# Three whole weight slots and wider weight packets in an expert layer

### Which function is being tuned?

```python
h = layer_norm(patches(x)) @ W + b          # 960 tokens, 1024 -> 512, normed again
h = h + attention(layernorm(h))             # 16 heads of 32, causal, 15 tokens a row
t = layernorm(h)                            # the input of the expert layer
scores = softmax(t @ gate_w.T); topk_w, topk_i = top_k(scores, 6)      # of 64 experts
buf = up to 64 tokens of each expert
g = einsum('ech,ehi->eci', buf, w_gate)     # w_gate, w_up: 64 x 512 x 352
u = einsum('ech,ehi->eci', buf, w_up)
y = einsum('eci,eih->ech', silu(g) * u, w_down)                        # w_down: 64 x 352 x 512
out = h + weighted_sum(y) + silu(t @ sw_gate) * (t @ sw_up) @ sw_down  # a shared expert
```

### What does the change do?

The host lays the two experts of a pair side by side, so that each partition's share of a piece is one contiguous run: 11264 bytes of gate, 11264 of up, 8192 of down, and 4096 of the last 96 rows of down (`w_rest`). A pair is then 4 transfers and not 7. The third slot is made whole (gate and up over `H`, which grows to hold them, down and rest in weight memory of the dense stage; the buffer `spare` goes), and pairs take the three slots in rotation. A transfer waits for the product of three pairs before, and again for the third transfer before it. SyncE's and TensorE's expert turns are written out and no longer loops. In the last round the shared expert's down products and its store come ahead of the down products and stores of pairs 30 and 31.

```diff
         def piece(sp, i, k, pair):
-            gate, up, down, rest = wslot[i]
-            if k < 4:
-                w, src, h = ((gate, w_gate), (up, w_up))[k // 2] + (k % 2,)
-                to, of = w[h], src[bass.ds(2 * pair + h, 1)].rearrange("e (p c) i -> p (e c) i", p=P)
-            elif k < 6:
-                to = down[k - 4]
-                of = w_down[bass.ds(2 * pair + k - 4, 1), 0:FULL * P, :].rearrange("e (c p) n -> p (e c) n", p=P)
-            else:
-                to = rest[0:I - FULL * P]
-                of = w_down[bass.ds(2 * pair, 2), FULL * P:I, :].rearrange("e p n -> p e n")
-            sp.dma_start(to, of).then_inc(w_in[i][k], 16)
+            n = P if k < 3 else I - FULL * P
+            src = (w_gate, w_up, w_down, w_rest)[k][pair * n:pair * n + n, :]
+            sp.dma_start(wslot[i][k][0:n], src).then_inc(w_in[i][k], 16)
...
+        def landed(eng, k, pair):
+            eng.wait_ge(w_in[pair % SLOTS][k], 16 * (pair // SLOTS) + 16)
...
-            load_again(sp, 0, gate_and_up, 3, 1, freed_by=0)
-            load_again(sp, 1, gate_and_up, 4, 1, freed_by=1)
-            load_again(sp, 0, down, 3, 1, freed_by=0)
-            load_again(sp, 0, gate_and_up, 5, 2)
-            load_again(sp, 1, down, 4, 1, freed_by=1)
-            with sp.Fori(0, EPAIRS // 2 - 3) as j:
-                load_again(sp, 1, gate_and_up, 2 * j + 6, j + 2)
-                load_again(sp, 0, down, 2 * j + 5, j + 2)
-                load_again(sp, 0, gate_and_up, 2 * j + 7, j + 3)
-                load_again(sp, 1, down, 2 * j + 6, j + 2)
-            load_again(sp, 0, down, EPAIRS - 1, EPAIRS // 2 - 1)
+            def gate_and_up(pair):
+                done(sp, g_mm, pair - SLOTS)
+                if pair > SLOTS:
+                    landed(sp, 1, pair - 1)
+                piece(sp, pair % SLOTS, 0, pair)
+                done(sp, u_mm, pair - SLOTS)
+                if pair > SLOTS + 1:
+                    landed(sp, 2, pair - 2)
+                piece(sp, pair % SLOTS, 1, pair)
+
+            def down(pair):
+                done(sp, y_mm, pair - SLOTS)
+                if pair > SLOTS:
+                    landed(sp, 3, pair - 1)
+                piece(sp, pair % SLOTS, 2, pair)
+                if pair + 1 < EPAIRS:
+                    landed(sp, 0, pair + 1)
+                piece(sp, pair % SLOTS, 3, pair)
+
+            gate_and_up(SLOTS)
+            for pair in range(SLOTS + 1, EPAIRS):
+                gate_and_up(pair)
+                down(pair - 1)
+            down(EPAIRS - 1)
...
             def expert_turn(q, pair, r, more):
                 first = isinstance(pair, int) and r == 0
-                shared = q == ROUND - 1 and not first
-                if shared:
+                last = isinstance(pair, int) and r == ROUNDS - 1
+                shared = not first and q >= (2 if last else ROUND - 1)
+                if shared and not (last and q == 3):
                     add_shared(r, pair)
...
-            with pe.Fori(1, ROUNDS - 1) as r:
-                for q in range(ROUND):
-                    expert_turn(q, ROUND * r + q, r)
-            for q in range(ROUND):
-                expert_turn(q, EPAIRS - ROUND + q, ROUNDS - 1)
+            for p in range(EPAIRS - 2):
+                expert_turn(p % ROUND, p, p // ROUND)
+            p, t = EPAIRS - 2, ROUNDS - 1
+            gate_up(3, p + 1)
+            inner(2, p)
+            s_inner(t, 1)
+            s_down(t, 0)
+            s_down(t, 1)
+            inner(3, p + 1)
+            down(2, p)
+            down(3, p + 1)
```

More of the change, by code:

```diff
@@ L39, in build @@
 def build(nc, x, x_cols, w_tok, b_tok, gb1, g2, b2, wq_t, wk_t, wv_t, wo_t, gamma, beta, gate_t,
-          w_gate, w_up, w_down, sw_gate, sw_up, sw_down, out):
+          w_gate, w_up, w_down, w_rest, sw_gate, sw_up, sw_down, out):
     TOK, IN = x.shape
@@ L46, in build @@
     HEADS = HID // D
-    E, _, I = w_gate.shape
+    E, I = gate_t.shape[1], w_gate.shape[1] // (2 * KH)
     IC = [(c * P, min(P, I - c * P)) for c in range(-(-I // P))]
@@ L93, in build @@
         score_bank = [bank[4], bank[5], bank[6], bank[1]]
-        h_mem = sb("H", [P, TILES * HID])
-        H = h_mem[0:TILE, :].rearrange("p (t n) -> p t n", t=TILES)
+        SLOT_GU = 2 * KH * I
+        h_mem = sb("H", [P, 2 * SLOT_GU])
+        assert 2 * SLOT_GU >= TILES * HID
+        H = h_mem[0:TILE, 0:TILES * HID].rearrange("p (t n) -> p t n", t=TILES)
         X2T = sb("X2T", [P, KH, TOK])
@@ L105, in slot_of @@
         def slot_of(gate, up, down, rest):
[L108 to L111, removed]
+            return gate, up, down, rest
         def ring_slot(t):
[L114 to L117, removed]
+            d = 2 * FULL * HID
+            return slot_of(t[:, WD:WD + GU], t[:, WD + GU:WD + 2 * GU], t[:, 0:d], t[:, d:WD])
         RING = 2 * GU + WD
@@ L140, in build @@
         ring1 = sb("ring1", [P, RING])
-        spare = sb("spare", [P, KH * I])
         work_words = {0: 0, 2: 0}
@@ L187, in build @@
         work_words[2] = KI * TILE + IN + HID
-        third_rest = carve(2, 2 * HID)
         xgT = [carve(2, KH * P).rearrange("p (c q) -> p c q", c=KH) for _ in range(2)]
@@ L193, in build @@
         xg = [carve(2, ROW) for _ in range(ROUND)]
-        gu, d = KH * I, FULL * HID
         wo_at = KI * HID + 3 * KH * HID
         sw_end = KH * SI
[L199 to L202, removed]
+        assert 2 * FULL * HID <= KH * HID and sw_end + 2 * HID <= KI * HID
+        third = slot_of(h_mem[:, 0:GU], h_mem[:, GU:2 * GU], wmem[:, wo_at:wo_at + 2 * FULL * HID],
+                        wmem[:, sw_end:sw_end + 2 * HID])
         wslot = [ring_slot(ring0), ring_slot(ring1), third]
@@ L314, in build @@
         h_out = sem("h_out")
-        PIECES = 7
+        PIECES = 4
+        SLOTS = 3
         w_in = [[sem(f"w_in{i}_{k}") for k in range(PIECES)] for i in range(3)]
@@ L468, in _ @@
             load_pair(sp, 1, 1)
-            piece(sp, 2, 0, 2)
             with sp.Fori(1, TILES - 4) as t:
@@ L475, in _ @@
             sp.dma_start(swg, sw_gate.rearrange("(p c) n -> p c n", p=P)).then_inc(sw_in, 16)
-            piece(sp, 2, 5, 2)
+            piece(sp, 2, 3, 2)
             dense_turn(TILES - 3, False, False)
+            sp.wait_ge(h_out, 16 * (TILES - 2))
+            piece(sp, 2, 0, 2)
             done(sp, qkv_mm, 3 * TILES - 1)
@@ L485, in _ @@
             dense_turn(TILES - 2, False, False)
-            done(sp, s_mm, TILES * KH - 1)
-            piece(sp, 2, 6, 2)
             done(sp, o_mm, TILES - 1)
-            piece(sp, 2, 3, 2)
+            piece(sp, 2, 2, 2)
             dense_turn(TILES - 1, False, False)
             sp.wait_ge(h_out, 16 * TILES)
-            for k in (1, 2, 4):
-                piece(sp, 2, k, 2)
+            piece(sp, 2, 1, 2)
             sp.wait_ge(sc, 3)
@@ L496, in _ @@
                 .then_inc(score_out, 16)
-            gate_and_up, down = range(0, 4), range(4, PIECES)
-            load_again(sp, 0, gate_and_up, 3, 1, freed_by=0)
-            load_again(sp, 1, gate_and_up, 4, 1, freed_by=1)
-            load_again(sp, 0, down, 3, 1, freed_by=0)
-            load_again(sp, 0, gate_and_up, 5, 2)
-            load_again(sp, 1, down, 4, 1, freed_by=1)
-            with sp.Fori(0, EPAIRS // 2 - 3) as j:
-                load_again(sp, 1, gate_and_up, 2 * j + 6, j + 2)
-                load_again(sp, 0, down, 2 * j + 5, j + 2)
-                load_again(sp, 0, gate_and_up, 2 * j + 7, j + 3)
-                load_again(sp, 1, down, 2 * j + 6, j + 2)
-            load_again(sp, 0, down, EPAIRS - 1, EPAIRS // 2 - 1)
+            def gate_and_up(pair):
[20 more added lines that the diff above has]
+            down(EPAIRS - 1)
             sp.wait_ge(merged, 16)
@@ L838, in _ @@
                     expert_turn(q, ROUND * r + q, r)
-            for q in range(ROUND):
+            for q in range(2):
                 expert_turn(q, EPAIRS - ROUND + q, ROUNDS - 1)
+            gated(ROUND - 1, EPAIRS - 1)
+            s_turned(ROUNDS - 1, 1)
+            s_result(ROUNDS - 1)
+            for q in (2, 3):
+                result(q, EPAIRS - ROUND + q)
         @block.vector
@@ L1499, in rows, with gate_up @@
                 ins.then_inc(xg_tp, 1)
-            def gate_up(q, pair, slot, turn_no):
+            def gate_up(q, pair):
                 i = q % 2
-                gate, up, _, _ = wslot[slot]
+                gate, up, _, _ = wslot[pair % SLOTS]
                 done(pe, xg_ev, pair)
@@ L1506, in gate_up @@
                 for b, w, s in ((0, gate, g_mm), (1, up, u_mm)):
-                    for h in range(2):
-                        pe.wait_ge(w_in[slot][2 * b + h], 16 * turn_no + 16)
+                    w = w.rearrange("p (e c i) -> p e c i", e=2, c=KH)
+                    landed(pe, b, pair)
                     for c in range(KH):
@@ L1511, in gate_up @@
                             ins = pe.matmul(bank[b][CAP * h:CAP * h + CAP, 0:I], xgT[i][:, c, CAP * h:CAP * h + CAP],
```

(45 more changed lines are left out.)

### Where does the old version spend its time?

How to read it: one execution, slowest core, us unless ns; L and a number is a source line. 1 busy time by engine, 2 the same in 40 slices (tenths; PEclk the granted TensorE clock), 3 DMA queues, 4 the chain that set the end, 5 groups by cost and what they waited for, 6 DMA issues and landing times.

```text
span 792.2 us, 10654 instructions
## 1 busy us (share of the span) xinstructions
PE 655.5 (83%) x3508; PEld 324.0 (41%) x3508; DVE 266.4 (34%) x666; ACT 156.9 (20%) x313; POOL 139.5 (18%) x129
## 2 busy tenths in 40 slices
PE   5888999999989685999979879879979888878940
PEld 1334544544545542455335335334434434434410
DVE  1886486888585473111101101101101101101100
ACT  1122442342341341111111111111111111111110
POOL 1112201210201203132211121112112112111020
PEclk9998999999988797999999999999989999999985
DMA  9971641200210544999999999999999999999945
GB/s 292 316 275 44 234 123 50 76 25 25 94 55 1 192 162 120 359 303 320 347 310 309 334 331 313 331 322 328 339 306 326 324 332 350 317 313 338 307 74 99
DMA packets 61935, 186.48 MB, mean 235 GB/s; under 512 B 7084, under 2 KB 7212, under 8 KB 61268
## 3 DMA queue, kind: packets, MB, share of 16 engines
q1 hardware_dynamic: 51939, 162.00, 59.0%
q0 software_dynamic: 9968, 24.14, 14.2%
HBM read 169.20 MB, written 18.87 MB: 237 GB/s over the span
## 4 chain that ended last, share of the span: by engine, by line
DMA 48%; PE 27%; DVE 11%; issue 7%; ACT 4%; POOL 0%; SPq 0%; ACTq 0%; DVEq 0%; POOLq 0%
DMA ring<-in_w_down 18%; DMA ring<-in_w_gate 15%; DMA ring<-in_w_up 13%; PE bank L1245 8%; PE bank L1259 5%; PE bank L1511 4%; PE bank L1379 3%; PE bank L1532 2%; DVE st_h L868 2%; PE bank L1328 1%; DMA out<-work,list_out 1%; PE bank L1344 1%; DVE hvar L973 1%; PE bank L1346 1%; DVE work L979 1%
## 5 line engine op out<-in xcount | busy, mean ns | idle before, releaser
L1511 PE MATMUL bank<-ring,work 128*64 128x352 f32 x992 | 161.9, 471 | 36.2 <-DMA ring<-in_w_up 27.4
L1511 PEld LDWEIGHTS bank<-ring,work 128*64 128x64 f32 x992 | 78.6, 140 | 125.8 <-issue 90.4
L1245 PE MATMUL bank<-wmem,work 128*120 128x512 f32 x256 | 115.4, 606 | 2.5 <-DVE wmem L959 1.8
L1532 PE MATMUL bank<-ring,work 128*64 128x512 f32 x372 | 92.7, 635 | 23.2 <-DMA ring<-in_w_down 13.1
L595 POOL DMA_INDIRECT out<-work,list_out x32 | 50.9, 1592 | 317.2 <-ACT work L810 205.4
L1201 DVE COPY work<-bank 128x256 f32<-128x256 f32 x32 | 13.6, 425 | 276.5 <-PE bank L1519 276.5
L1379 PE MATMUL bank<-wmem,work 128*120 128x352 f32 x256 | 78.7, 460 | 0.0
L552 POOL TENSOR_TENSOR work<-work,seen 120x480 f32<-120x480 f32 x32 | 38.0, 1219 | 191.0 <-ACT work L692 191.0
L1245 PEld LDWEIGHTS bank<-wmem,work 128*120 128x120 f32 x256 | 46.3, 186 | 61.3 <-issue 58.6
L1259 PE MATMUL bank<-wmem,work 128*120 128x512 f32 x112 | 57.6, 647 | 1.0 <-DVE wmem L883 1.0
L1532 PEld LDWEIGHTS bank<-ring,work 128*64 128x64 f32 x372 | 27.5, 142 | 74.0 <-issue 74.0
(11 more groups left out here) (145 smaller groups left out, 599.6 us busy)
## 6 DMA issues: line engine op xcount, KB each, us to landing
ring<-in_w_gate SPq DMA_DIRECT2D x62, 704.0 KB, 7.3
ring<-in_w_up SPq DMA_DIRECT2D x62, 704.0 KB, 5.9
ring<-in_w_down SPq DMA_DIRECT2D x62, 512.0 KB, 5.6
ring<-in_w_down SPq DMA_DIRECT2D x31, 384.0 KB, 7.3
work<-in_x SPq DMA_DIRECT2D x8, 480.0 KB, 5.7
work<-in_x_cols SPq DMA_DIRECT2D x7, 480.0 KB, 3.6
wmem<-in_w_tok SPq DMA_DIRECT2D x4, 512.0 KB, 6.5
out<-ring POOLq DMA_DIRECT2D x4, 512.0 KB, 10.2
```

The lines of the kernel that those rows point to most:

```text
L1245: ins = pe.matmul(b[0:TILE, 0:cols], of[:, c, :], w[:, c, :], start=(c == 0), stop=(c == n - 1))
L1511: ins = pe.matmul(bank[b][CAP * h:CAP * h + CAP, 0:I], xgT[i][:, c, CAP * h:CAP * h + CAP], w[h][:, c, :], start=(c == 0), stop=(c == KH - 1))
L1532: ins = pe.matmul(bank[4][CAP * h:CAP * h + CAP, :], hT[i][0:w, c, CAP * h:CAP * h + CAP], of, start=(c == 0), stop=(c == len(IC) - 1))
```

### How long did it take before?

| what | value |
|---|---|
| time, median of 3 runs | 789.46 us (787.54 to 791.07) |
| the profiled execution's own time | 793.77 us |
| its span in the trace | 792.2 us |
| TensorE matmul busy | 655.5 us, 83% |
| VectorE, ScalarE, GpSimd busy | 266.4, 156.9, 139.5 us |
| mean granted TensorE clock | 0.944 of full speed |
| DMA packets, bytes | 61935, 186.48 MB, mean 235 GB/s |
| chain that ended last | DMA 48%, TensorE 27%, VectorE 11% |

### What did the forecast say?

Expert-weight transfers were taken to bound the kernel from about 314 us; 1.2 us saved on some 27 pairs, 32 us, with 1 to 2 us from the last round, led to 756 us, between 738 and 775 us.

### Did it help?

Run time went down by 3.3%.

The changed kernel takes 761.05 us in the median of 4 runs (756.43 to 767.67), beside 788.5 us for the kernel before, also of 4 runs: a ratio of 0.967, 95% interval 0.961 to 0.972, and 27 us less. The profiled executions span 758.5 and 792.2 us; they lie at different places of their spreads, so their difference of 33.7 us is some 6 us more than that of the medians. Some executions are over a per cent longer than the fastest of their kernel, at a lower granted clock; the ratios leave them out, the medians do not.

The account below looks back on a forecast made before the run.

Parts of the forecast that it names:

- What bounds the kernel: From about 314 us to the last down product, expert-weight transfers bind: 15.15 us a pair, of which TensorE needs 12.96 us.
- 27 of the 32 pairs: Expert stage: a saving of 1.2 us a pair, to 13.9 us, on some 27 pairs, 32 us.
- What the packets give: Expert-weight transfers: wider packets cut engine time from 12.6 to 11.1 us a pair, taking 1.5 us from 15.15 us.
- The forecast's own line: Weight packets: about 33 ns for any packet and 0.0374 ns a byte, from rates with 5632- and 2048-byte packets.
- The third slot: Expert stage: takes up jitter that would otherwise cost more; its later loads change little; no size given.
- The last round: End of expert stage: the shared store, 4.05 us, goes first while TensorE still works, giving back 1 to 2 us.
- The side that could have turned it: TensorE's written-out turns: fetching instructions through saturated engines costs over 1.5 us a pair, about 800 us; slower 0.07.

### Why the time came out as predicted, and which steps did not hold

**The main cause.** The expert stage is bound by the weight transfers, and two things in the change make them faster, with shares of like size. One is that each pair's weights are issued in four whole pieces, three of them in flight, and no longer in seven smaller ones: with the packets as they were and the rest of the change in place the time is 0.980 of the kernel before (0.971 to 0.988; 769.56 us), and 0.982 with gate and up cut in two transfers issued together (772.6 us). The other is the wider packets, which take it from there to 0.967 (0.961 to 0.972; 761.05 us). With the old packets and the old seven half pieces, but all the rest of the change in place, the kernel took 789.31 us, ratio 1.004 (0.9985 to 1.0094). So by the ratios about 2.0 of 3.3 per cent come from how the transfers are issued and about 1.3 from the packets, each ratio good to 0.5 to 0.9 points either way. The profiled executions put the packets higher. In the middle of the stage a pair took 15.15 us before and 14.96 us with seven half pieces and the rest of the change, 14.48 us with whole pieces of old packets, and 13.7 us with wide packets (13.9 us in the runs with two slots and with the old last round): 0.5 to 0.7 us for the pieces, 0.5 to 0.8 us for the packets.

**What bounds the kernel: right, but for the first pairs.** It was forecast that the transfers set the pace of the pairs, at 15.15 us, with TensorE not far behind at 12.96 us. In the middle of the stage the rate rose from 324 to 355 GB/s with the engines busy throughout, and TensorE's work in 250 us from 211 to 224 us. A pair in mid-stage was forecast at 13.9 us and took 13.7 to 14.1 us, by where it is read. It was also said to hold from about 314 us on. By the chain that ended last it holds from 338 us on, when pair 5's gate transfer starts; until then the chain runs through TensorE. In both kernels TensorE is busy 58.58 us of 60 from 326 to 386 us, on weights fetched ahead, and though the transfers moved 372 GB/s there for 323, pair 8's store came no sooner after pair 0's (102.86 us, beside 97.13 us before). The gain comes later. The forecast counted it on 27 of the 32 pairs, which are the pairs from 5 on.

**What the packets give: mis-sized.** The step took two rates of the kernel before, 376 and 362 GB/s while only 5632-byte packets were in flight and 297 GB/s while 2048-byte packets were, put the whole contrast down to the packets' width, and drew a line through it: 33 ns a packet, 1.5 us a pair. Measured, the wide packets give 0.5 to 0.8 us a pair in mid-stage, a third to a half of that. Over the 31 pairs between the two stores it is 13.0 us in the profiled executions, and less by the medians, 769.56 - 761.05 = 8.5 us. The old packets alone ran at 343 GB/s in mid-stage when issued in whole pieces. So part of the contrast was probably the way they were issued: the 297 GB/s stretch had down weights in 512 and 384 KB transfers, three at a time.

**What was not in the sum: the larger pieces.** The change also turned transfers of 384 to 704 KB, three in flight, into transfers of 384 to 1408 KB, three in flight. This was seen only as fewer transfers and had no term. The forecast's own line gave 12.6 us for a pair's weights where 15.15 us were measured, and the other 2.5 us were carried over whole, without asking what they held. The pieces give 0.5 to 0.7 us a pair in mid-stage. Over the 31 pairs they give 12 to 20 us (419.44 us with whole pieces of old packets, beside 431.62 us with seven half pieces and the rest of the change and 439.35 us before). The two errors nearly cancel: the sum of both, 1.0 to 1.5 us a pair, stands in the place of the forecast 1.2 us from packets alone. That 761 us was measured where 756 us was said is in good part luck, as about half of the gain had another reason than the one given.

**How the larger pieces act is not settled.** Depth is needed: wide packets in four pieces with two in flight took 793.03 us, and the engines' share fell to 0.94. Depth alone is not enough: seven half pieces with six in flight took 782.61 us, although a gate transfer then took 12.1 us to land and not 7.2; that is 0.995 of the kernel before, where three in flight gave 1.004. The count of transfers is not it either: seven a pair, issued in pairs with the waits of the four pieces, took 772.6 us. What remains is the step in which transfers are issued and waited for, whole pieces against halves; why it matters when both keep the engines busy (share 1.04 with six in flight, 1.02 with whole pieces) no run here shows.

**The third slot: no effect.** It was to take up jitter. With wide packets and two slots in rotation the kernel took 763.08 us, ratio 0.965; with old packets and two slots 764.16 and 773.35 us, beside 769.56 us with three. An effect below a per cent would not show. The transfers did not wait for a slot to begin with: in the kernel before, from 400 to 650 us, SyncE waited 188 us for earlier transfers and 0.7 us for a product.

**The last round: no effect.** It was to give 1 to 2 us. With the old order the kernel took 760.16 us, in one execution, and the merging transfer started 24.58 us after pair 30's transposes, beside 25.47 us in the new order. Three stores of 3.9 to 5.0 us run in series whichever goes first. The first of the three can start only when its product is done, and the shared expert's second down product now stands ahead of it.

**The side that could have turned it: not borne out.** Fetching the written-out turns was to cost perhaps more than the packets give. They raise the instructions fetched from 0.25 to 0.41 MB; the run at ratio 1.004 (old packets, seven half pieces, all else changed) has them, and its interval leaves at most 0.9% for their cost, if nothing else in it gave time back.

**A hole that was not seen.** In the first pairs the new order of waits leaves a hole in the transfers: 64 GB/s at a share of 0.22 from 322 to 326 us, where the kernel before moved 362 GB/s. That is some 3 us of transfer time, and some 2 us if the hole of the kernel before at 338 us (share 0.71) is set against it, an estimate from these shares. TensorE worked on through it, 3.52 us of 4 as before (3.53). What it costs in the end no run here shows.

The Trainium skill, "DMA: Bandwidth & Descriptors", section Bandwidth, advises to batch transfers to 1 MiB or more for at least 75% of the peak, from transfers that GpSimd issues. 1408 KB pieces beside 704 KB ones agree in direction here, where SyncE issues, with 769.56 us beside 789.31 us. But whole pieces cut into 704 KB transfers issued together (772.6 us) show that the size of the single transfer is not what counts.

### What carries over to other kernels?

Where a stage is bound by transfers, a change of layout usually changes the packets, the size of the transfers and the bytes in flight together; give each a term of its own, and measure a kernel that has the one without the other. Rates read from two stretches of one kernel differ by everything that differs between the stretches, and a line through two such points carries all of it. More slots do not help when the transfers wait for each other and not for a slot: read first what the queue's waits end on (here 188 us on transfers, 0.7 us on a product).

### What did the runs show that was not expected?

With the old packets in seven half pieces, twice as many transfers in flight raised the time to landing of the same 704 KB from 7.2 to 12.1 us and moved the ratio only from 1.004 to 0.995, while the same halves issued two at a time, with whole pieces waited for, came to 0.982. With 1408 KB transfers in 11264-byte packets two in flight do not fill the engines: share 0.94 and 322 GB/s, beside 1.02 and 355 GB/s with three. The Trainium skill, "DMA: Bandwidth & Descriptors", section Specifications, gives about 358 GB/s as one core's half of what a stack of memory delivers to two. The mean of 355 GB/s in mid-stage lies just below it. The 396 GB/s of a single stretch of 4 us lies above it, and there the measurement decides: it is no bound on a short stretch. No run here shows whether it or the packets' own cost holds the mean.
